# Making the edge codes and run flags between the first 40 units of a graph layer

## The edit

The making of the codes is cut by chunk, and the store gets a function of its own. VectorE and ScalarE now enter the units at once; their first 40 units are written out, and between them stand the chunks, the load, the stores and the flags. `chunk_due` puts the chunks of VectorE after units 4, 8, 12, 16 and 20 and those of ScalarE one unit later, the stores of the codes after ScalarE's unit 21, VectorE's flags after unit 28, and the stores of the flags after ScalarE's unit 29. The load of the previous targets now comes ahead of the stores of the codes. TensorE, GpSimd and SyncE keep their order.

```diff
-    def on_vector(self, dve):
+    def on_vector(self, dve, i):
...
+        at = slice(i * self.width, (i + 1) * self.width)
+        if i == 0:
+            dve.wait_ge(self.come, 32)
+        else:
+            dve.wait_ge(self.cast, 4 * i)
...
-    def on_scalar(self, act):
+    def on_scalar(self, act, i):
...
+    def store(self, act):
         act.wait_ge(self.cast, 4 * CHUNKS)
         act.wait_ge(self.flagged, CHUNKS)
         for r in range(EDGE_ROWS):
...
+CODE_GAP = 4
+CODE_UNITS = 40
+
+
+def chunk_due(s, lag):
+    i, r = divmod(s - CODE_GAP - lag, CODE_GAP)
+    return i if r == 0 and i >= 0 else None
...
         @block.vector
         def _(dve):
-            codes.on_vector(dve)
-            flags.on_vector(dve)
             nc.vector.memset(u.acc[:, RING - 1, :, :], 0.0).then_inc(zeroed, 1)
             dve.wait_ge(zeroed, 1)
...
-            staggered(dve, 3, 1, step)
+            for s in range(-3, CODE_UNITS):
+                step(s, s % RING)
+                i = chunk_due(s, 0)
+                if i is not None and i < CHUNKS:
+                    codes.on_vector(dve, i)
+                if i == CHUNKS + 1:
+                    flags.on_vector(dve)
+            staggered(dve, -CODE_UNITS, 1, step, head=CODE_UNITS)
 
         @block.scalar
         def _(act):
             codes.load(act)
-            codes.on_scalar(act)
-            flags.load(act)
-            flags.on_scalar(act)
...
-            staggered(act, 4, 0, step)
+            for s in range(-4, CODE_UNITS):
+                step(s, s % RING)
+                i = chunk_due(s, 1)
+                if i is not None and i < CHUNKS:
+                    codes.on_scalar(act, i)
+                if i == CHUNKS - 1:
+                    flags.load(act)
+                    codes.store(act)
+                if i == CHUNKS + 1:
+                    flags.on_scalar(act)
+            staggered(act, -CODE_UNITS, 0, step, head=CODE_UNITS)
             codes.stored(act)
             flags.stored(act)
```

More of the change, by code:

```diff
@@ L360, in on_scalar @@
-    def on_scalar(self, act):
-        nc = self.nc
[L362 to L369, removed]
+        at = slice(i * self.width, (i + 1) * self.width)
@@ new lines, in on_vector @@
+        if i == 0:
+            dve.wait_ge(self.come, 32)
+        else:
+            dve.wait_ge(self.cast, 4 * i)
+        nc.vector.tensor_scalar(self.low[:, :], self.here[:, at], P - 1, None, ALU.bitwise_and).then_inc(self.cut, 1)
+        nc.vector.tensor_scalar(self.high[:, :], self.here[:, at], 7, None, ALU.logical_shift_right).then_inc(self.cut, 1)
+        nc.vector.tensor_tensor(self.rows[:, 4, at], self.here[:, at], self.next[:, at], ALU.is_equal).then_inc(self.flagged, 1)
+        dve.wait_ge(self.cut, 2 * i + 2)
@@ new lines, in on_vector @@
+        nc.vector.tensor_tensor(self.low2[:, :], self.low[:, :], self.low[:, :], ALU.mult).then_inc(self.squared, 1)
+        nc.vector.tensor_tensor(self.whole[:, :], self.high[:, :], self.high[:, :], ALU.mult).then_inc(self.squared, 1)
+        dve.wait_ge(self.squared, 2 * i + 2)
+        nc.vector.tensor_tensor(self.whole[:, :], self.whole[:, :], self.low2[:, :], ALU.add).then_inc(self.summed, 1)
+        dve.wait_ge(self.summed, i + 1)
+        nc.vector.tensor_scalar(self.part[:, 0, :], self.whole[:, :], -256, None, ALU.bitwise_and).then_inc(self.parted, 1)
@@ new lines, in on_vector @@
+        nc.vector.tensor_scalar(self.part[:, 1, :], self.whole[:, :], 255, None, ALU.bitwise_and).then_inc(self.parted, 1)
+    def on_scalar(self, act, i):
+        nc = self.nc
+        at = slice(i * self.width, (i + 1) * self.width)
+        act.wait_ge(self.cut, 2 * i + 2)
+        nc.scalar.copy(self.rows[:, 0, at], self.low[:, :]).then_inc(self.cast, 1)
+        nc.scalar.copy(self.rows[:, 1, at], self.high[:, :]).then_inc(self.cast, 1)
+        act.wait_ge(self.parted, 2 * i + 2)
+        for r in range(2):
+            nc.scalar.copy(self.rows[:, 2 + r, at], self.part[:, r, :]).then_inc(self.cast, 1)
```

## What the kernel has to compute

```python
# first layer: graph attention
emb = (x @ W).reshape(N, 8, 16)
src_scores = jnp.einsum('nhc,ch->nh', emb, a_left)
tgt_scores = jnp.einsum('nhc,ch->nh', emb, a_right)
ex = jnp.exp(leaky_relu(src_scores[src] + tgt_scores[tgt], 0.2))
denom = segment_sum(ex, tgt)
out = segment_sum(emb[src] * (ex / (denom[tgt] + EPS))[:, :, None], tgt)
x = layernorm(x + out + bias)
# second layer
k_j = k[src] + edge_attr @ We;  v_j = v[src] + edge_attr @ We
logits = jnp.sum(q[dst] * k_j, axis=-1) / sqrt(16)
alpha = exp(logits - segment_max(logits, dst)[dst])   # divided by its segment sum
conv = segment_sum(alpha * v_j, dst) + x @ Wskip + bskip
h = layernorm(conv + x);  x = layernorm(x + layernorm(gelu(h @ Wf1 + bf1) @ Wf2 + bf2 + h))
```

## Baseline

| what | value |
|---|---|
| time, median of 3 runs | 8898.0 us |
| profiled execution, its time and span | 8899.66 us, span 8898.0 us |
| busy: PE, DVE, ACT, POOL | 7089.5, 6271.2, 3982.9, 6091.7 us |
| the gathers of the first layer (L587, GpSimd) | 3136 of 949 ns, 2975.7 us |
| idle time of GpSimd before these gathers | 1001.8 us, of it "issue" 882.9 us |
| POOL busy in 170 to 200 us of the span | 0.00 of 30.00 us |
| POOL busy in 450 to 1000 us of the span | 418.31 of 550.00 us |

### Profiler output for the unedited kernel

One profiled execution on the slowest core, in us unless ns is written; L12 is line 12 of the kernel. 1 busy time (PEld: TensorE's weight loads), 2 busy tenths in 40 slices (PEclk: granted clock), 3 DMA queues, 4 the chain that ended last, 5 costly groups with the idle time before them and its releaser, 6 DMA issues. The chain is left out here.

```text
span 8898.0 us, 299165 instructions
## 1 busy us (share of the span) xinstructions
PE 7089.5 (80%) x77340; PEld 5927.0 (67%) x77340; DVE 6271.2 (70%) x22084; ACT 3982.9 (45%) x11797; POOL 6091.7 (68%) x6608
## 2 busy tenths in 40 slices
PE   2666666666677777776679999999999999999966
PEld 2555555555666666664257777888888888888854
DVE  4444444444444444456978888999999999999977
ACT  0322222333333333332045555666666666666644
POOL 1777777777777777774267777777777777777600
PEclk6555555555555555555689999999999999999988
DMA  6333333333333333334455566666666666666622
GB/s 161 77 75 75 76 75 75 76 76 76 76 77 77 77 77 78 78 78 99 145 159 167 171 171 170 173 173 174 175 175 177 177 178 178 177 179 177 169 67 60
DMA packets 1242172, 1101.28 MB, mean 124 GB/s; under 512 B 542070, under 2 KB 1080198, under 8 KB 1241468
## 3 DMA queue, kind: packets, MB, share of 16 engines
q0 software_dynamic: 263024, 684.84, 28.2%
q1 hardware_dynamic: 910334, 391.91, 16.4%
q10 hardware_dynamic: 68750, 23.83, 1.1%
HBM read 916.07 MB, written 183.64 MB: 124 GB/s over the span
## 5 line engine op out<-in xcount | busy, mean ns | idle before, releaser
L587 POOL DMA_INDIRECT g_rows<-table,g_index x3136 | 2975.7, 949 | 1001.8 <-issue 882.9
L587 POOL DMA_INDIRECT e_rows<-kv_table,e_index x3136 | 2972.0, 948 | 957.3 <-issue 923.0
L674 PE MATMUL g_p_sum<-g_wgt,g_hot_f 128*128 128x136 f32 x7040 | 1918.8, 454 | 106.6 <-DVE g_wgt L760 22.5
L674 PEld LDWEIGHTS g_p_sum<-g_wgt,g_hot_f 128*128 128x128 f32 x7040 | 1637.3, 330 | 337.2 <-DVE g_wgt L760 275.3
L647 ACT CAST g_hot_f<-g_hot 128x512 f32<-128x512 bf16 x880 | 543.9, 618 | 2616.1 <-DVE g_hot L638 2613.6
L655 PE MATMUL g_p_hot<-k_ident_b,g_hot 128*128 128x128 bf16 x3520 | 534.9, 307 | 1198.7 <-DVE g_hot L638 1197.9
L655 PEld LDWEIGHTS g_p_hot<-k_ident_b,g_hot 128*128 128x128 bf16 x3520 | 302.7, 130 | 1273.2 <-DVE g_hot L638 1272.3
L735 DVE TENSOR_TENSOR g_score<-g_rows,g_p_tgt 128x32 f32<-128x32 f32 x880 | 163.5, 186 | 1260.8 <-POOLq L81 894.0
L1254 PE MATMUL e_p_sum<-e_wgt,e_hot_f 128*128 128x136 f32 x7040 | 1013.1, 287 | 2.3 <-DVE e_wgt L1184 2.3
L743 DVE SCALAR_TENSOR_TENSOR g_acc<-g_acc,g_unit,g_p_sum 128x136 f32<-128x136 f32 x880 | 312.5, 355 | 851.5 <-PE g_p_sum L674 821.5
L1254 PEld LDWEIGHTS e_p_sum<-e_wgt,e_hot_f 128*128 128x128 f32 x7040 | 881.8, 191 | 2.6 <-issue 2.6
(11 more groups left out here) (201 smaller groups left out, 14618.1 us busy)
## 6 DMA issues: line engine op xcount, KB each, us to landing
e_attr<-in_attr_t SPq DMA_DIRECT2D x880, 128.0 KB
e_qblk<-q_table SPq DMA_DIRECT2D x880, 96.0 KB
agg<-g_acc SPq DMA_DIRECT2D x880, 68.0 KB
agg<-e_acc SPq DMA_DIRECT2D x880, 68.0 KB
g_rows<-table,g_index POOLq DMA_INDIRECT x3136
e_rows<-kv_table,e_index POOLq DMA_INDIRECT x3136
g_cols<-in_dst_cols SPq DMA_DIRECT2D x880, 2.0 KB
g_tblk<-tgt SPq DMA_DIRECT2D x880, 6.0 KB
```

Source lines behind the costliest of these rows:

```text
L587: nc.gpsimd.indirect_dma_start(out=self.rows[:, (slot + 1) % RING, t, :], out_offset=None, in_=self.table, in_offset=bass.IndirectOffsetOn ...
L674: last = nc.tensor.matmul(u.p_sum[p % banks][:, :, :].rearrange("p h c -> p (h c)"), u.hot_f[:, p, t, :], u.wgt[:, p, t, :, :].rearrange(" ...
```

## Timing with the edit

The changed kernel takes 8852.34 us (median of five runs, 8845.96 to 8863.15 us) against 8898.0 us before (five runs, 8894.39 to 8900.24 us).

A forecast was written before the change was run, and what follows sets the result against it. GpSimd's gathers were taken to set the first layer's pace, about 5.0 us per unit. Removing the 59 us head gap, less 19 us of new wait and 5 us for traffic, gave 35 us of gain: 8863 us, range 8841 to 8884 us.

The forecast's parts named there:

- GpSimd paces the first layer: First layer: GpSimd's four gathers take about 5.0 us per unit, and the other engines wait for its rows.
- its stop after eight groups: Head of the first layer: GpSimd's 59.38 us wait for VectorE's first weighting was to go, counted as 59 us.
- The new wait: GpSimd at the second block of stores: 49 us of delay less 30 us leaves some 19 us of waiting.
- 7 us left over from the chunks: Code-making chunks between units, about 6.5 us each, five of them: some 7 us of delay remains.
- 20 us from the first block of stores: Unit 21: code stores (16 us) and the load of the previous rows hold ScalarE some 20 us.
- 8 us recovered: Between the two blocks of stores: delay made up at about 1 us per unit, 8 us in all.
- 30 us from the second block with the flags' comparison: Unit 29: flag stores hold ScalarE about 27 us, behind the 3.49 us comparison.
- 30 us of lead: GpSimd can run about six groups ahead of the weighting, 30 us by estimate.
- 5 us allowed for traffic: Stores share the transfer engines with the gathers: 5 us of loss allowed.
- The feared way to no gain: Thirteen stores take twice 43 us, ScalarE blocks units over 85 us, gap moves to unit 30: about 8900 us; no separate chance.
- 35 us were forecast as gain: Whole kernel: the sum 59 - 19 - 5 = 35 us of gain.

## Review

### Why the prediction was right in sign and range, and short in the gain

**What sets the end was read rightly.** The forecast said that GpSimd paces the first layer and that its stop after eight groups goes away. It did: the stop of 59.4 us is gone, the waits for the weighting fell from 68.2 to 14.4 us, and the layer's gathers run 3947.2 us instead of 3997.6 us. This is the main cause of the measured 45.7 us between the medians (8898.0 to 8852.34 us).

**Which part of the moved work mattered.** The forecast had the whole head as one. With the codes made ahead of the units as before, and only their stores and the flags moved (to units further apart), the stop was 1.3 us and the gathers ran 3945.7 us: moving the code making itself gained about 1 us at the head. With the code stores and the load of the previous targets ahead too, the stop was 21.9 us. So the code stores with the load behind them held about 20.6 us of the stop (before the change their issues took 16.02 and 3.72 us), and the flags, their wait and their eight stores about 37.5 us.

**The new wait was mis-sized, and this is the step that failed.** The forecast had 7 us left over from the chunks, 20 us from the first block of stores, 8 us recovered, 30 us from the second block with the flags' comparison, and 30 us of lead, which makes a wait of 19 us; measured were 4.63 us. The delay can be read from the timelines: with all engines in step, a weighting starts 8.05 us or little more after the last gather of its group ends, and what exceeds this is delay.
- The chunks left 1.6 us in place of 7. Behind a chunk the weightings mostly caught up with GpSimd before the next one; ahead of the first block (at 253.76 us) the weighting came 9.68 us after its gathers.
- A block's whole length was counted as delay, although one unit's 5.0 us pass within it in any case. The first block added 14.4 us in place of 20 (16.0 us of delay at 274.09 us), the comparison and the second block 24.3 us in place of 30 (33.5 us of delay at 333.65 us).
- The recovery between them was 6.8 us in place of 8 (9.2 us of delay left at 294.34 us).
- The lead was 26 us and not 30. Before the change, with all in step, GpSimd refilled a slot 26.7 us after the weighting that freed it had ended, as in the rows below; where it waited, it did so after 0.8 us, which leaves 25.9 us. In the changed kernel GpSimd itself lost some 3.4 us beside the second block, 2.55 us of it in the gather beside the flags' making, and this brought the lead to about 29.3 us. That 30 us came out nearly right is luck.

```profile
352.37 0.71 DVE L760 TENSOR_TENSOR g_wgt<-g_rows,g_p_w 128x544 f32<-128x544 f32 x1
...
379.79 0.94 POOL L587 DMA_INDIRECT g_rows<-table,g_index  x1 [0.30 <-issue]
```

So 33.5 us of delay met 29.3 us of lead, which leaves 4.2 us of wait beyond the usual 0.3 us.

That this is a matter of lead is shown by three kernels. With the thirteen stores in one block, ScalarE was held for 49.3 us, the delay reached 43.3 us, and GpSimd waited 16.6 us. With only the flags and their stores between the units, the delay reached 23.1 us, less than the lead, and no wait came of it. With the two blocks 16 units apart in place of 8, there was none at either.

**Of the 5 us allowed for traffic 3.7 us came, and not all of it is traffic.** GpSimd's issue time grew by 2.5 us: seven gaps beside the stores or just behind them rose from 0.3 to as much as 1.6 us. That traffic makes them was not tried. Its gathers took 1.2 us more, and the largest single term there is another: the gather beside the two instructions that make the flags took 3.49 us instead of 0.94. Before the change these ran while GpSimd stood still.

**The feared way to no gain did not come.** The thirteen issues took about 47.7 us beside the gathers (18.46, 0.54 and 28.68 us), against 42.7 us before, not twice as much.

So 35 us were forecast as gain and 50.4 us appeared in the first layer. In the span 47.3 us are left, since the stages behind the first layer took some 4 us longer. The change does not touch them, and why they did was not tried; the runs of the changed kernel also spread over 17 us, against 6 us before. The forecast had no term for them: that the median came within 11 us of it, and not some 15, is in this part luck.

### What to carry to other kernels

When a paced engine stands still at a stage's head, ask which part of the head lies beyond the lead that its ring of buffers gives: here the code making hardly did, and the stores, issued by an engine that the units need, did. Measure the lead where all runs in step, and do not count the buffers: it was 26 us here, about five units, with a ring of eight. Work set between units costs the pacing engine its length less one unit's time and less the lead, so a block below the lead cost nothing, and two blocks must lie far enough apart for the delay to be made up: here about 1 us per unit, 4.6 us of wait with 8 units between them and none with 16. Check also whether the moved work now runs beside an engine that it slows.

### What the runs showed of the hardware

- An issue by ScalarE of a store of one row of codes or flags takes 0.54 to 0.56 us when it stands alone between units (the first of the codes 0.65 us); in a row, the seven behind the first took 28.68 us, 4.1 us each. The issue of the load of the previous targets took 0.34 us between units and 3.72 us right behind the code stores, as it stood before the change. By the Trainium skill, "Perfetto Trace Analysis", section "DMA Instruction — HWDGE (DVE, Sync)", the profiled length of such an issue includes a wait for the lock on the descriptor generator; the 4.1 us behind another store against 0.54 us alone fit that.
- Gathers issued by GpSimd lengthen beside wide VectorE instructions. Of the two that make the flags, the comparison takes 3.48 us and the one behind it 0.99 us. In the changed kernel and the four variants of it, one gather started 0.21 to 1.14 us after the comparison had begun and took 3.49 to 4.42 us in place of 0.94 us; whenever it started, it ended 4.62 or 4.63 us after the comparison's start, 0.12 us behind the end of the second instruction. So it was held until VectorE was done, and not slowed in proportion. By the Trainium skill, "SBUF — State Buffer", section "SBUF: two separate sides", GpSimd is locked out of the port pair that it shares with VectorE, and cannot write the descriptors of such a transfer, while VectorE runs an instruction in a mode that uses that pair too. The end at 0.12 us behind VectorE agrees with a lock; no run here shows the mode or separates the port from another cause.
- The same five chunks cost the gathers some 1 us each in the changed kernel (0.62 and 0.35 us over 0.94) and 2.8 us each with one store per unit (one gather of 3.57 to 3.73 us and one of 1.08 us), about 9 us in all (5 x 1.8). In these two kernels and in that with one block of stores, a gather that started 0.18 us or 0.31 to 0.34 us behind the chunk's first instruction took the long time and ended 3.91 us behind it, and one at 0.21 us or 0.36 to 0.38 us took 1.09 or 0.94 us, the next ones then 1.56 and 1.29 us. So the cost goes with hundredths of a microsecond in the start; why was not tried, nor whether the wider spread of the changed kernel's times comes from there.
